# The last phase of a four-phase network: four batches in one program, the end of one batch interleaved with the start of the next

### What does this kernel compute?

```python
# L0, L1: attention layers; L2: a four-layer Mamba stack, which ends in
x = rmsnorm(x, final_norm_w)
# L3, once per batch
h = _layernorm(x, ln1_g, ln1_b)
x = x + _mha(h, h, sa_wq, ..., sa_bo)          # self-attention, 512 keys
h = _layernorm(x, ln2_g, ln2_b)
x = x + _mha(h, context, ca_wq, ..., ca_bo)    # cross-attention, 64 keys
h = _layernorm(x, ln3_g, ln3_b)
return x + gelu(h @ mlp_w1.T + mlp_b1) @ mlp_w2.T + mlp_b2
```

### What was edited?

The four batches become one program, without barriers between them and with counts that run on. It goes in five turns (b, a): in each turn the closing part of batch b (o3, n5, q4, cross-attention, o4, n6, MLP) is issued on every engine interleaved with the opening part of batch a = b + 1 (nf, n4, q3, k3, context, v3), and then comes the self-attention of a. The first turn has no b, the last no a. x has two buffers, the norms have two sets of buffers (early and late), q4 its own tile, and the transposed probabilities of the cross-attention share the tile of the hidden layer. x of the second next batch is fetched once its buffer has been stored. The weights come in three transfers with a semaphore each, behind the first x and context, and the first batch waits only for those that it needs. The diff is cut: lines taken away, and the bodies of helpers that are moved unchanged, are left out.

```diff
-            def pe_cross(self, pe, name, q, kbd, vbd, wide_heads):
+            def pe_cross(self, pe, name, q, kbd, vbd, wide_heads, beside=None):
...
                     if u >= 3:
                         flip(u - 3)
+                    if beside:
+                        beside(u)
...
-            def dve_cross(self, dve, name):
+            def dve_cross(self, dve, name, beside=None):
...
                     if u >= 1:
                         total(u - 1)
+                    if beside:
+                        beside(u)
...
-            x = sb("x", [P, ND, T])
+            xs = sb("x", [P, 2, ND, T])
...
-            q3 = sb("q3", [P, ND, T])
+            q3, q4 = sb("q3", [P, ND, T]), sb("q4", [P, ND, T])
...
+            st.pt = hid[:, :, :].rearrange("p (g h) t -> p g h t", g=2)
+            pr = st.prog
+            late_norm, late_rs, late_ln = sb("late_norm", [P, 2 * ND, T]), sb("late_rs", [P, T]), sb("late_ln", [P, ND, T])
+            early = (st.dx, st.sq, st.rs, st.ln)
+            late = (late_norm[:, 0:ND, :], late_norm[:, ND:2 * ND, :], late_rs, late_ln)
+
+            def x_of(b):
+                return xs[:, b % 2, :, :]
+
+            turns = [(None, 0), *((b, b + 1) for b in range(B - 1)), (B - 1, None)]
+                    def fetch(b):
+                        sp.dma_start(x_of(b), hs[b].rearrange("p (k t) -> p k t", k=ND)[:, :, KEYS:S2])\
+                            .then_inc(x_here[b % 2], 16)
+
+                    def fetch_context(b):
+                        sp.dma_start(cx[:, :, :], ctx_in[b].rearrange("p (k t) -> p k t", k=2)).then_inc(context_loaded, 16)
+
+                    sp.dma_start(v3[:, :], v3_in).then_inc(v3_loaded, 16)
+                    fetch(0)
+                    fetch_context(0)
+                    sp.dma_start(w3[:, 0:W3["so"]], w3_in[:, 0:W3["so"]]).then_inc(self_weights, 16)
+                    sp.dma_start(w3[:, W3["so"]:W3["w1"]], w3_in[:, W3["so"]:W3["w1"]]).then_inc(cross_weights, 16)
+                    sp.dma_start(w3[:, W3["w1"]:W3N], w3_in[:, W3["w1"]:W3N]).then_inc(mlp_weights, 16)
+                    fetch(1)
+                    for b in range(B):
+                        if b + 1 < B:
+                            sp.wait_ge(pe_done, pr.pe.at(f"{b} v4"))
+                            fetch_context(b + 1)
+                        sp.wait_ge(dve_done, pr.dve.at(f"{b} l3 down 1 out"))
+                        sp.dma_start(out[b].rearrange("p (k t) -> p k t", k=ND), x_of(b)).then_inc(x_stored, 16)
+                        sp.wait_ge(x_stored, 16 * (b + 1))
+                        if b + 2 < B:
+                            fetch(b + 2)
+
+                @block.tensor
+                def _(pe):
+                    def mean(name, src, ready):
+                        pe.wait_ge(*ready)
+                        bk, emptied = st.lin.take(f"{name} mean", pr.dve, f"{name} centred {ND - 1}")
+                        if emptied:
+                            pe.wait_ge(*emptied)
+                        for k in range(ND):
+                            mm = nc.tensor.matmul(bk, mean_w, src[:, k, :], start=k == 0, stop=k == ND - 1)
+                        mm.then_inc(pe_done, pr.pe.step(f"{name} mean"))
+
+                    def var(name, buffers):
+                        bk, emptied = st.lin.take(f"{name} var", pr.act, f"{name} log")
+                        if emptied:
+                            pe.wait_ge(*emptied)
+                        for k in range(ND):
+                            pe.wait_ge(act_done, pr.act.at(f"{name} squares {k}"))
+                            mm = nc.tensor.matmul(bk, mean_w, buffers[1][:, k, :], start=k == 0, stop=k == ND - 1)
+                        mm.then_inc(pe_done, pr.pe.step(f"{name} var"))
+
...
+                    for b, a in turns:
+                        if b is not None:
+                            pe.wait_ge(dve_done, pr.dve.at(f"{b} s3 o 1 out"))
+                            pe.wait_ge(cross_weights, 16)
+                            st.pe_linear(pe, f"{b} o3", mat3("so"), o3, 2, range(2), pr.dve)
+                        if a is not None:
+                            var(f"{a} nf", early)
+                        if b is not None:
+                            mean(f"{b} n5", x_of(b), (dve_done, pr.dve.at(f"{b} o3 1 out")))
+                        if a is not None:
+                            mean(f"{a} n4", x_of(a), (dve_done, pr.dve.at(f"{a} final norm")))
+                        if b is not None:
+                            var(f"{b} n5", late)
+                        if a is not None:
+                            var(f"{a} n4", early)
+                        if b is not None:
+                            pe.wait_ge(dve_done, pr.dve.at(f"{b} n5 out"))
+                            st.pe_linear(pe, f"{b} q4", mat3("cq"), late[3], 2, range(2), pr.dve)
+                        if a is not None:
+                            pe.wait_ge(dve_done, pr.dve.at(f"{a} n4 out"))
+                            pe.wait_ge(self_weights, 16)
+                            st.pe_linear(pe, f"{a} q3", mat3("sq"), early[3], 2, range(2), pr.dve)
+
+                        def keys(u):
+                            if a is not None and u in (2, 4):
+                                st.pe_linear(pe, f"{a} k3", mat3("sk"), early[3], 2, [u // 2 - 1], pr.dve)
+                        if b is not None:
+                            pe.wait_ge(dve_done, pr.dve.at(f"{b} q4 1 out"))
+                            st.pe_cross(pe, f"{b} x3", q4, kbd3, vbd3, False, keys)
+                            pe.wait_ge(dve_done, pr.dve.at(f"{b} x3 o 1 out"))
+                            st.pe_linear(pe, f"{b} o4", mat3("co"), o3, 2, range(2), pr.dve)
+                            mean(f"{b} n6", x_of(b), (dve_done, pr.dve.at(f"{b} o4 1 out")))
+                        else:
+                            keys(2)
+                            keys(4)
+                        if a is not None:
+                            context(a)
+                        if b is not None:
+                            var(f"{b} n6", late)
+                        if a is not None:
+                            values(a)
+                        if b is not None:
+                            pe.wait_ge(mlp_weights, 16)
+                            pe.wait_ge(dve_done, pr.dve.at(f"{b} n6 out"))
+                            st.pe_linear(pe, f"{b} l3 up", mat3("w1", 2, FF), late[3], ND, range(FF // P), pr.act)
+                            pe.wait_ge(act_done, pr.act.at(f"{b} l3 up {FF // P - 1} out"))
+                            st.pe_linear(pe, f"{b} l3 down", mat3("w2", 8, D), hid, FF // P, range(ND), pr.dve)
+                        if a is not None:
+                            pe.wait_ge(dve_done, pr.dve.at(f"{a} k3 1 out"))
+                            pe.wait_ge(act_done, pr.act.at(f"{a} v3 {NT - 1} out"))
+                            st.pe_self(pe, f"{a} s3", q3, keys_of, values_of, plan3)
...
+                @block.scalar
...
+                    for b, a in turns:
+                        nc.scalar.preload_act_table_set(EXP_AND_LN)
+                        if a is not None:
+                            act.wait_ge(x_here[a % 2], 16 * (a // 2 + 1))
+                            squares(f"{a} nf", early, x_of(a))
+                            rstd(f"{a} nf", early)
+                        if b is not None:
+                            squares(f"{b} n5", late)
+                        if a is not None:
+                            squares(f"{a} n4", early)
+                        if b is not None:
+                            rstd(f"{b} n5", late)
+                        if a is not None:
+                            rstd(f"{a} n4", early)
+                        if b is not None:
+                            st.act_cross(act, f"{b} x3")
+                        if a is not None:
+                            act.wait_ge(pe_done, pr.pe.at(f"{a} k4"))
+                            for j in range(2):
+                                nc.scalar.activation(ksb[:, j, :], st.full(f"{a} k4")[:, j * KEYS:(j + 1) * KEYS], ACT.Identity,
+                                                     bias=vec3("ck")[:, j:j + 1])\
+                                    .then_inc(act_done, pr.act.step(f"{a} k4 out" if j else None))
+                        if b is not None:
+                            squares(f"{b} n6", late)
+                            rstd(f"{b} n6", late)
+                        if a is not None:
+                            if a == 0:
+                                act.wait_ge(pool_done, pr.pool.at("zeros"))
+                            for t in range(NT):
+                                act.wait_ge(pe_done, pr.pe.at(f"{a} v3 {t}"))
+                                for g in range(2):
+                                    nc.scalar.activation(
+                                        v3s[:, t, g, :].rearrange("p (j c) -> p j c", c=144)[:, :, 0:16],
```

(199 more changed lines are left out.)

### What does the profiler show before the change?

How to read it: one execution, slowest core, us unless ns; L and a number is a source line. 1 busy time by engine, 2 the same in 40 slices (tenths; PEclk the granted TensorE clock), 3 DMA queues, 4 the chain that set the end, 5 groups by cost and what they waited for, 6 DMA issues and landing times. The chain is left out here.

```text
span 4876.0 us, 51713 instructions
## 1 busy us (share of the span) xinstructions
PE 3948.4 (81%) x16584; PEld 2010.6 (41%) x16584; DVE 3116.3 (64%) x4144; ACT 2340.9 (48%) x4404; POOL 2119.4 (43%) x2146
## 2 busy tenths in 40 slices
PE   6987997898798678887888788887888586868687
PEld 3443443344344234443444444444444242424343
DVE  2543353273254179998999989998999562626353
ACT  2322331232232167776777667776777342424242
POOL 0210120030021067887788777777778430303121
PEclk9998998999999889999999999999999898888889
DMA  3000000000000232333322233232322100000000
GB/s 132 1 1 10 1 1 11 0 1 0 11 1 1 73 87 79 89 90 85 98 79 66 81 107 89 76 87 72 91 79 70 66 1 10 1 10 1 10 1 5
DMA packets 131771, 215.91 MB, mean 44 GB/s; under 512 B 18928, under 2 KB 118512, under 8 KB 124336
## 3 DMA queue, kind: packets, MB, share of 16 engines
q1 hardware_dynamic: 131216, 201.08, 14.4%
q0 software_dynamic: 288, 11.53, 0.6%
HBM read 186.26 MB, written 26.30 MB: 44 GB/s over the span
## 5 line engine op out<-in xcount | busy, mean ns | idle before, releaser
L1608 POOL TENSOR_TENSOR m_db<-m_u,m_bb 128x512 f32<-128x512 f32 (+1 forms) x1280 | 1466.8, 1166 | 451.0 <-DVE m_hh L1560 448.3
L1560 DVE TENSOR_TENSOR_SCAN m_hh<-psum,m_kept,m_db 128x512 f32<-128x512 f32 (+1 forms) x1024 | 1194.9, 1200 | 30.3 <-POOL m_u L1653 17.5
L1359 ACT ACTIVATE psum<-m_dt,m_am 128x512 f32<-128x512 f32 (+1 forms) x1280 | 818.3, 644 | 412.7 <-DVE m_hh L1560 408.7
L1287 PE MATMUL psum<-cst,m_hh 128*128 128x128 f32 x4608 | 661.9, 284 | 330.9 <-DVE m_yt L1574 219.1
L1287 PEld LDWEIGHTS psum<-cst,m_hh 128*128 128x128 f32 x4608 | 522.1, 144 | 766.4 <-DVE m_yt L1574 434.2
L1297 PE MATMUL psum<-m_ys,cst 128*128 128x512 f32 x1024 | 547.5, 617 | 0.0
L647 POOL TENSOR_SCALAR a_pr<-a_pr,a_ri 128x512 f32<-128x512 f32 x256 | 174.7, 696 | 683.2 <-DVE a_ri L589 683.2
L1574 DVE SCALAR_TENSOR_TENSOR m_yt<-psum,m_bc,m_yt 128x512 f32<-128x512 f32 x600 | 436.4, 727 | 53.2 <-PE psum L1287 52.1
L647 POOL TENSOR_SCALAR c_pr<-c_pr,c_ri 128x512 f32<-128x512 f32 x256 | 174.6, 696 | 578.9 <-DVE c_ri L589 578.9
L1371 ACT ACTIVATE m_ys<-psum,m_bc 128x512 f32<-128x512 f32 x512 | 344.2, 672 | 26.1 <-PE psum L1287 25.2
L509 POOL TENSOR_TENSOR a_pr<-a_pr,a_ri 128x512 f32<-128x512 f32 x64 | 66.6, 1042 | 624.3 <-DVE a_ri L479 624.3
(11 more groups left out here) (211 smaller groups left out, 5955.9 us busy)
## 6 DMA issues: line engine op xcount, KB each, us to landing
m_bb<-b_rows SPq DMA_DIRECT2D x48, 1024.0 KB, 4.8
m_xr<-x_line SPq DMA_DIRECT2D x128, 192.0 KB, 3.6
m_bb<-b_rows SPq DMA_DIRECT2D x32, 768.0 KB, 4.2
m_xr<-x_line SPq DMA_DIRECT2D x128, 160.0 KB, 3.3
m_xr<-x_line SPq DMA_DIRECT2D x128, 128.0 KB, 3.1
m_xr<-x_line SPq DMA_DIRECT2D x128, 96.0 KB, 3.1
a_w1b<-w1b_in POOLq DMA_DIRECT2D x1, 7168.0 KB, 29.2
x_line<-m_xc SPq DMA_DIRECT2D x32, 192.0 KB, 4.4
```

The costliest lines, as they stand in the source:

```text
L1287: mm = nc.tensor.transpose(s[:, e * P:(e + 1) * P], hh[:, n % 2, e, t * P:(t + 1) * P], ident)
L1359: nc.scalar.activation(bank(DECAY[u % len(DECAY)])[:, 0:w], dt[:, g % 2, e, 0:w], ACT.Exp, scale=am[:, layer_of(g) % 2, e * DS + n:e * DS ...
L1560: nc.vector.tensor_tensor_scan(hh[:, n % 2, e, 0:w], bank(DECAY[u % len(DECAY)])[:, 0:w], db[:, u % 4, 0:w], kept[:, n, e:e + 1] if g % NI ...
L1608: nc.gpsimd.tensor_tensor(db[:, u % 4, 0:w], us[:, g % 2, e, 0:w], bb[:, at % 2, n % 4, 0:w], ALU.mult).then_inc(pool_done, pr.pool.step(f ...
```

### What were the times without the change?

| what | value |
|---|---|
| time, median of 3 | 4868.99 us |
| the profiled execution's own time, and its span | 4877.75 us, 4876.0 us |
| mean granted clock of TensorE | 0.933 of full speed |
| batch 2 of the last phase, 4374 to 4625 us: stretch | 251.00 us |
| in it busy: PE, DVE, ACT, POOL | 193.89, 117.37, 87.48, 51.97 us |
| in it granted clock | 0.88 |

### What was expected?

No engine bounds the last phase; waits through in-order queues do. Savings of 31.5 us net per boundary, 94.5 in all, plus 10 at the start and 5 for the self-attention's pace, gave 4760 us, range 4730 to 4788.

### What happened to the run time?

Faster: a run takes 2.4% less time than it did.

The changed kernel takes 4754.92 us (median of 4 executions, 4749.16 to 4757.91) against 4869.98 us beside it: a ratio of 0.9761, 95% interval 0.9744 to 0.9778, so 115 us less. The forecast was 4760 us with a range of 4730 to 4788.

A forecast was written before the change was run, and what follows sets the result against it.

The forecast's parts named there:

- The time removed per boundary: At each of three batch boundaries: 41.5 us from store to first scores, 10.4 in barrier, load and table, 31.1 in opening.
- The time given back per boundary: Opening work not hidden in the closing part, 10 us: norms 3, q3 3, k3 evictions 3, context and v3 1.
- The start of the phase: From first load to work on x: 11 us less, of which context now following the keys returns 1 to 2.
- The pace of the self-attention: TensorE begins self-attention at half pace but may begin at full pace behind the MLP: 5 us less in all.
- The rival: New order holds TensorE at half pace through the self-attentions: 146 us more, about 4905 us; chance of slower 0.02.

### Why was the prediction right?

The change gained because the opening of a batch, a chain of waits from engine to engine, now runs inside the waits of the closing part of the batch before. With the openings issued behind the closing parts instead, and all else as changed, the kernel took 4832.88 us in place of 4754.92: 78.0 of the 115 us, 26.0 per boundary. With x fetched only after the store of the batch before as well, it took 4867.93, so another 35.1 us are the early load. What then remains to the kernel before (4869.64), the earlier start and the barriers, came to 1.7 us, not clear of noise. With the openings of batches 1 to 3 left out altogether it took 4736.18: of an opening that costs 33.3 us alone (32.36 from store to scores, and 0.96 by which the scores now precede the store), 6 to 7 remain.

**The time removed per boundary** was forecast as 41.5 us, from store to first scores. The three boundaries of the kernel before had 43.7, 41.5 and 41.2 us, and after it the scores start 0.96 us before the store: 43.1 us in the mean. This step held.

**The time given back per boundary** was forecast as 10 us, and came out at 5.1 against the profile of the kernel before, at 6.0 against the kernel with the openings left out, and at 7.3 (33.3 less 26.0) by the kernel whose openings follow the closing parts. This is the term that was mis-sized most. The chain of waits of the changed kernel in the closing part of batch 1 shows which steps of the opening became part of the path (start, us, engine, output, line):

```profile
4236.98 1.42 DVE c_x L1976 x2
4238.45 2.00 PE psum L1760 x4
4243.82 1.41 DVE c_late_ln L1937 x2
4246.09 7.13 PE psum L316 x16
4265.74 1.41 DVE c_k L1998 x2
4272.23 1.41 DVE c_k L1998 x2
...
4299.80 1.69 DVE c_vbd L1956 x8
4301.52 3.72 PE psum L1800 x16
4305.27 13.99 PE psum L316 x32
```

L1976 is the final norm of the next batch, the second half of the 7.13 us is its q3, L1998 its k3 and L1800 its v3. Against the kernel with the openings left out, in the mean of the three closing parts, the way from the self-attention to q4 grew from 14.65 to 16.75 us (+2.1, forecast 3); the cross-attention from its first scores to its first output matmul from 24.49 to 27.18 (+2.7, forecast 3 for the k3 evictions on VectorE); the way from the third norm's mean to the MLP from 9.27 to 10.01 (+0.7, forecast 1). For q3 the forecast was 3, and q4's first matmul to the first cross scores grew by 1.5, from 6.65 to 8.10: by little in batch 1 (6.97), by 2.0 in batches 0 and 2. Another 0.7 came in the cross-attention's output matmuls, and the first half of the MLP gave 1.7 back, which sums to 6.0. What q3 cost and what the MLP gave back go by TensorE's pace. The changed kernel, q4 and the first half of the MLP in the closing part of batch 1, and the same two in the last:

```profile
4246.09 3.70 PE L316 MATMUL psum<-c_late_ln,c_w 128*128 128x512 f32 x8 [2.10 <-DVE c_late_ln L1942]
...
4305.27 13.97 PE L316 MATMUL psum<-c_late_ln,c_w 128*128 128x512 f32 x32
...
4664.97 6.62 PE L316 MATMUL psum<-c_late_ln,c_w 128*128 128x512 f32 x8 [3.75 <-DVE c_late_ln L1942]
...
4721.08 15.67 PE L316 MATMUL psum<-c_late_ln,c_w 128*128 128x512 f32 x32 [3.80 <-issue]
```

Where the opening's matmuls fill the gap ahead, the granted clock stands at its upper level of 2.4 GHz for more of the time (0.92 to 0.94 of full speed in the three interleaved closing parts, 0.90 in the last): the MLP's first half starts with no gap in all three and is 1.7 us shorter. For q4 this is no rule: behind a gap of 2.10 us it took 3.70 us in batch 1, but 5.39 and 5.40 in batches 0 and 2, whose closing parts are the longer ones (107.9 and 107.5 us against 105.6), and behind the 3.75 us of the closing parts without an opening it took 5.3 to 6.8. The forecast counted the interleaved matmuls as delay alone and looked for TensorE's pace only in the self-attention. The Trainium skill, "TensorE: Matmul & The Clock Gate", section "What's actually happening", says that the array's clock has two levels, 1.2 and 2.4 GHz, and that it is at the lower one when idle; the trace agrees, with a norm's statistics of 3.56 us behind 8.22 us of waiting, in the kernel with the late load, and of 1.88 us without a gap.

**The start of the phase** was forecast at 11 us less 1 to 2, and gave 7.1: the first scores come 42.4 us after the first load, before 49.5. Work on x did start 12.0 us earlier, relative to that load. But 4.9 us were lost again on the way to the scores, where 1 to 2 were forecast: 2.3 up to q3, where TensorE is at half pace longer (the third statistic took 3.75 us in place of 1.96), and 2.6 behind it, where the keys and values of the context now lie ahead of v3 on the path. TensorE's granted clock in this stretch was 0.65 of full speed in place of 0.70.

**The pace of the self-attention.** The forecast read from the rows that TensorE begins a self-attention at half pace, and counted 5 us in all for its beginning at full pace behind the MLP. That reading was wrong: in the kernel before, too, the first two pairs of scores ran at full pace, eight matmuls in 1.99 us, and the pace fell with the third or fourth pair. The sum came near, 4.1 us: two of the four took 104.9 us in place of 107.6, one 107.6 in place of 106.4. But the mechanism isn't shown: with the openings left out the scores follow the MLP directly as well, and those three self-attentions took 106.4 us each, the same as with an opening issued alone ahead of them. So this hit is luck. In the changed kernel the pace halves 4 to 7 us after the first scores (2.08 us for the scores of a pair in place of 1.13), with a wait of 2.04 us for ScalarE's exponentials ahead. The rival, TensorE at half pace through the whole self-attention for 4905 us, did not come: scores at 1.13 us are back 24 to 27 us after the first. Its price took the transposes' surplus as half that of the scores; eight transposes take 1.97 us at half pace and 1.10 at full, so it is nearly as much.

**The errors offset each other.** In us, forecast against the trace: three boundaries 94.5 against 114.0 (3 x (43.1 - 5.1)), the start 10 against 7.1, the pace 5 against 4.1, and the last closing part 1.7 longer, not forecast. The trace's terms sum to 123.5, the forecast's to 109.5, and the measured medians differ by 115. The 8.5 us between trace and medians go with the profiled execution of the kernel before, which was 7.8 us longer than its median; each version of the changed kernel shows the same distance to it, 7.5 to 8.5 us, so the trace's terms against that kernel are likely that much too large in sum. So the mechanism of the forecast was right, the overlap of opening and closing part and the early load, but that its 4760 us lies within 5 us of 4754.92 is in part luck: the give-back was taken 3 to 5 us per boundary too large, and the pace of the self-attention came near without its reason.

### What carries over to other kernels?

When the engines run in program order and no engine is full, look for the chains that wait most and issue two independent ones alternately: here 33 us of opening cost 6 to 7. The Trainium skill, "Perfetto Trace Analysis", section "Optimization Strategy", says that interleaving may improve a kernel whose most-contended engine changes from regime to regime. This case goes beyond that: TensorE is the busiest engine in both stretches (22.08 of 32.36 us in an opening alone, 74.49 of 102.14 in a closing part without one), and the order of issue alone was still worth 78.0 us. Taking barriers away is worth little by itself if the load still waits for the store: that version took 4867.93 us against 4869.64.

### What did the runs show of the hardware?

A wait cost more than its length where TensorE stood in it, in three boundaries of one pair of kernels. With x fetched only after the store, TensorE's first statistics came 8.3 to 8.4 us further back against the store at each boundary (4369.65 behind a store at 4362.32, in place of 4347.87 before one at 4348.92, for instance), and yet the stretch from store to scores grew by 11.3, 8.9 and 10.4 us, and the time by 11.7 per boundary. Part of the surplus is those statistics themselves, 3.56 us in place of 1.88. For work put into a gap it is the other way round: q3 took 3.6 us of TensorE's time and delayed the cross-attention by 1.5 in the mean, since q4 ahead of it took 4.8 us in the mean, in place of 5.8 in the kernel with the openings left out, and the wait of 0.84 us behind q4 was filled.
